# Attention over a paged cache: one load of page numbers for a sequence, later transfers of new values, and another order of two VectorE operations

**Profile.** One profiled execution on the slowest core, in us unless ns is written; L12 is line 12 of the kernel. 1 busy time (PEld: TensorE's weight loads), 2 busy tenths in 40 slices (PEclk: granted clock), 3 DMA queues, 4 the chain that ended last, 5 costly groups with the idle time before them and its releaser, 6 DMA issues. The chain is left out here.

```text
span 3739.2 us, 63743 instructions
## 1 busy us (share of the span) xinstructions
PE 3194.3 (85%) x15256; PEld 2106.1 (56%) x15264; DVE 1549.0 (41%) x3913; ACT 1296.4 (35%) x3015; POOL 1553.2 (42%) x1335
## 2 busy tenths in 40 slices
PE   3689989898999899897888888888888897788887
PEld 2366656565666566565555655555555564455544
DVE  4244434433333343343333333333333343465555
ACT  1234333333433343333333333333333342122221
POOL 7444444444445454454444444444444441010010
PEclk8799999999999999998999999999999999899999
DMA  6533333333333333534333333333333334221110
GB/s 227 201 97 103 103 103 102 103 102 103 102 106 104 102 104 104 168 102 142 99 99 103 93 103 94 102 99 102 101 102 102 102 103 131 82 53 27 41 38 12
DMA packets 416538, 380.26 MB, mean 102 GB/s; under 512 B 83459, under 2 KB 347795, under 8 KB 415156
## 3 DMA queue, kind: packets, MB, share of 16 engines
q1 hardware_dynamic: 364676, 200.64, 18.3%
q0 software_dynamic: 50640, 174.92, 14.6%
q10 hardware_dynamic: 864, 0.63, 0.1%
HBM read 341.75 MB, written 25.85 MB: 98 GB/s over the span
## 5 line engine op out<-in xcount | busy, mean ns | idle before, releaser
L536 DVE CUSTOM_DVE_ANT_0 ps_s<-ps_s,mask 128x544 f32<-128x544 f32 x512 | 374.9, 732 | 1438.2 <-PE ps_s L359 1417.9
L211 POOL DMA_INDIRECT v_sb<-in_v_rows_w,v_row x512 | 496.1, 969 | 934.9 <-PE ps_oT L384 715.6
L358 PE MATMUL ps_s<-k_sb,qT 128*128 128x416 f32 x1024 | 497.5, 570 | 337.7 <-DMA k_sb<-in_kT 259.8
L318 PE MATMUL ps_t<-wqkv,xT 128*128 128x512 f32 x1536 | 725.6, 596 | 6.9 <-DMA xT<-x1T_scratch 6.9
L434 ACT ACTIVATE ps_s<-ps_s,nmax 128x544 f32<-128x544 f32 x512 | 352.4, 688 | 1023.8 <-DVE nmax L536 1023.8
L382 PEld LDWEIGHTS ps_oT<-pT,v_sb 128*128 128x128 f32 x4096 | 534.5, 194 | 175.4 <-issue 175.0
L342 PE MATMUL ps_t<-wo,oT 128*128 128x512 f32 x1024 | 568.5, 642 | 3.5 <-ACT v_raw L429 1.4
L382 PE MATMUL ps_oT<-pT,v_sb 128*128 128x128 f32 x4096 | 546.1, 277 | 0.0
L546 DVE TENSOR_SCALAR p_sb<-ps_s,rinv 128x544 f32<-128x544 f32 x512 | 401.5, 784 | 23.6 <-DVE rinv L543 0.3
L367 PEld LDWEIGHTS ps_pT<-ident_sb,p_sb 128*128 128x128 f32 x2048 | 265.2, 147 | 200.4 <-issue 198.7
L318 PEld LDWEIGHTS ps_t<-wqkv,xT 128*128 128x128 f32 x1536 | 264.9, 192 | 198.2 <-issue 191.0
(11 more groups left out here) (211 smaller groups left out, 3914.2 us busy)
## 6 DMA issues: line engine op xcount, KB each, us to landing
k_sb<-in_kT SPq DMA_DIRECT2D x2048, 64.0 KB
xT<-x1T_scratch POOLq DMA_DIRECT2D x32, 256.0 KB, 4.0
tab<-rope_scratch POOLq DMA_DIRECT2D x32, 256.0 KB, 4.1
v_sb<-in_v_rows_w,v_row POOLq DMA_INDIRECT x512
wo<-in_wo_w POOLq DMA_DIRECT2D x2, 4096.0 KB, 15.7
v_new<-v_raw SPq DMA_DIRECT2D x128, 64.0 KB, 3.1
y_scratch<-y_sb SPq DMA_DIRECT2D x32, 256.0 KB, 2.1
wqkv<-in_wqkv_w SPq DMA_DIRECT2D x6, 1024.0 KB, 12.7
```

Of the source, the lines that this page charges most:

```text
L211: e.indirect_dma_start(out=v_sb[:, b % 2, c, :], out_offset=None, in_=A["v_rows_w"], in_offset=bass.IndirectOffsetOnAxis(ap=v_row[:, b, c: ...
L318: m = e.matmul(ps_t[bank_of(t)][:, :], xT[:, k, :], wqkv[:, k, 512 * t:512 * t + 512], start=k == 0, stop=k == KC - 1)
L358: e.matmul(ps_s[u % 2][:, FROM:512], q, k_sb[:, b % 2, 0:PAGES1, h, :], start=True, stop=True)
L536: e.tensor_tensor_reduce(out=scores(u), in0=scores(u), in1=mask[:, b % 2, :], scale=-SCALE, scalar=3e38, op0=ALU.add, op1=ALU.min, accum_o ...
```

**Old kernel.**

- time, median of three runs: 3740.46 us (3738.46 to 3745.59)
- the profiled execution's own time: 3740.95 us
- its span in the profile: 3739.2 us
- TensorE (PE) busy: 3194.3 us, 85%
- TensorE weight loads (PEld) busy: 2106.1 us, 56%
- VectorE (DVE) busy: 1549.0 us, 41%
- ScalarE (ACT) busy: 1296.4 us, 35%
- GpSimd (POOL) busy: 1553.2 us, 42%
- mean granted TensorE clock: 0.934
- data moved: 380.26 MB, mean 102 GB/s

**Computes.**

```python
q = _rope(_rmsnorm(q, q_norm_w), pos)          # 32 heads of 128
k = _rope(_rmsnorm(k, k_norm_w), pos)          # 8 key heads
kc = k_cache[block_table].reshape(bsz, L, HK, D)   # 16 pages of 32 keys
vc = v_cache[block_table].reshape(bsz, L, HK, D)
k_all = jnp.concatenate([kc, k], axis=1)
v_all = jnp.concatenate([vc, v], axis=1)
scores = jnp.einsum('bqhd,bkhd->bhqk', q, k_all) * SCALE
scores = jnp.where(valid[:, None, None, :], scores, -1e+30)
probs = jax.nn.softmax(scores, axis=-1)
o = jnp.einsum('bhqk,bkhd->bqhd', probs, v_all)
return jnp.einsum('bse,de->bsd', o.reshape(bsz, seqlen, HQ * D), Wo)
```

**Modification.** The sixteen page numbers of a sequence are loaded into SyncE's registers by one instruction. The bound of 0 to 63, which each load had on its own, is applied once, by VectorE, to the whole table in place, and SyncE waits for that. A sequence's transfer of new values is issued one place later in the order of the round, and ahead of the wait for the scores and of the key transfers, not behind them. On VectorE the copy of the turned last keys of one unit comes ahead of normalising the next.

```diff
         def _(e):
             e.dma_start(bt[:, :], A["block_table"]).then_inc(dma_bt, 16)
-            e.wait_ge(dma_bt, 16)
+            e.wait_ge(bt_bounded, 1)
...
             def body(r, half, g):
                 for b in range(GB):
-                    pages = [e.value_load(bt[0:1, bass.ds(g * (GB * NPP) + b * NPP + j, 1)], min_val=0, max_val=PAGES - 1)
-                             for j in range(NPP)]
+                    _, pages = nc.values_load_multi_w_load_instructions(
+                        bt[0:1, bass.ds(g * (GB * NPP) + b * NPP, NPP)], engines=[mybir.EngineType.SP], min_val=0, max_val=PAGES - 1,
+                        skip_runtime_bounds_check_because="VectorE has bounded the page numbers in place")
+                    if b < 3 and not first(r):
+                        load_new(r, b + 1)
+                    if b == 3 and not last(r):
+                        load_new(r + 1, 0)
 
                     wait(e, scored, UNITS * r + HKH * (b - 1))
                     for j, page in enumerate(pages):
                         e.dma_start(k_sb[:, b % 2, j, :, :], A["kT"][bass.ds(page * HALVES + half, 1), :, :, :].rearrange("a d h s -> (a d) h s")).then_inc(dma_k[b % 2], 16)
-                    if b < 2 and not first(r):
-                        load_new(r, b + 2)
...
-                    if b >= 2 and not last(r):
-                        load_new(r + 1, b - 2)
...
-                    if ahead(r, u, 2) is not None:
-                        norm(*ahead(r, u, 2))
                     if ahead(r, u, 1) is not None:
                         copy_pT(*ahead(r, u, 1))
                     if ahead(r, u, 2) is not None:
+                        norm(*ahead(r, u, 2))
+                    if ahead(r, u, 2) is not None:
                         mask_next(*ahead(r, u, 2))
 
+            e.wait_ge(dma_bt, 16)
+            e.tensor_scalar(bt[:, :], bt[:, :], 0, PAGES - 1, ALU.max, ALU.min).then_inc(bt_bounded, 1)
             make_mask(0, 0)
```

More of the change, by code:

```diff
@@ L90, in attention @@
     wo_done, y_copied = sem("wo_done"), sem("y_copied")
-    passed = sem("passed")
+    passed, bt_bounded = sem("passed"), sem("bt_bounded")
     NT = (HQH + 2 * HKH) * D // 512
```

**Estimate beforehand.** The prediction took TensorE to bound the attention stage, losing time to late old keys set by SyncE's queue. Its sum, 3740 - 255 - 125 - 15 + 10, was about 3355 us, lowered to 3345, range 3290 to 3425.

**Effect.** New time over old: 0.8757, so faster.

The changed kernel takes 3274.87 us (3273.73 to 3279.47) against 3739.46 us for the one before in the same comparison: a ratio of 0.8757, interval 0.8748 to 0.8767. The forecast was 3345 us with a range from 3290 to 3425: the direction was right, but the time was 70 us shorter than forecast and lay outside the range.

What follows compares the result with a forecast made beforehand.

Steps and rivals of the forecast that it cites:

- Which stall limits the kernel: TensorE ahead of the score matmul: late keys, set by SyncE's queue; nearly all 259.8 us of waits go.
- The clock: TensorE in the attention stage: full-clock work missing around stalls, 3.5 to 4.5 us a round regained, 110 to 140 us.
- what VectorE's order is worth: VectorE copying the turned last keys before normalising: perhaps 15 of TensorE's 41.4 us of waits for that copy.
- the forecast's way to a slower kernel: Multi-load slower than sixteen loads, and normalising delaying each unit's probabilities by 0.1 us or more: about 3770 us, chance 0.015.
- The small terms: 10 us back for new waits on old-value gathers and GpSimd's rotation; slightly lower, 3345, for late keys within 35.3 us issue.
- its sum: Whole kernel: 3740 - 255 - 125 - 15 + 10, about 3355 us, before going slightly lower to 3345.
- 255 + 125: TensorE's gains in the sum: 255 us from key waits and 125 us from the clock.
- one common effect: SyncE's queue: moved wait for new values and single page load (1 to 4 us) together remove nearly all 259.8 us.

**Why the direction was right and the size wrong.**

**The main cause.** SyncE, which only issues transfers, set the time of the attention stage. Each of 128 sequence passes cost it 10.5 us of loading sixteen page numbers and some 8.6 us of issuing sixteen key transfers, and once a round it also waited for the new values. The keys came late twice a round, and TensorE idled 259.8 us ahead of them. With one load of page numbers in place of sixteen, bounded once by VectorE, and nothing else changed, the kernel took 3375.7 us against 3739.4: 364 us of the 465 us. Taking the bounds off sixteen separate loads gave 300 of these 364. The rest, 101 us, is the new order on VectorE, in which the copy of one unit's turned last keys goes ahead of normalising the next unit. It was worth that only together with the short loads: 3376.5 us without it and 3274.9 us with it, both with the transfers of new values moved, but 3739.4 and 3739.2 us in the kernel before.

**Which stall limits the kernel.** The prediction named late keys, traced them to SyncE's chain of page loads between two batches of transfers, and said that nearly all the waits would go. That was right: in the profile after none of TensorE's waits ends with a key transfer. It took one load as 1 to 4 us; from the end of one batch to the next transfer it is now 1.7 us.

**The clock.** The prediction added 110 to 140 us for matmuls that ran slowly after each stall. That was right as well. In the trace of the kernel before, TensorE around one stall, lines between left out:

```profile
1057.01 1.02 PE L342 MATMUL ps_t<-wo,oT 128*128 128x512 f32 x2
1064.90 0.94 PE L358 MATMUL ps_s<-k_sb,qT 128*128 128x416 f32 x2 [3.91 <-DMA k_sb<-in_kT]
1066.04 1.91 PE L342 MATMUL ps_t<-wo,oT 128*128 128x512 f32 x2
```

After 3.91 us of waiting the same two matmuls take 1.91 us, not 1.02: the granted clock is 0.50 from 1066 to 1068 us, which is 1.2 GHz in place of 2.4, and 1.00 again from 1070 to 1072. The Trainium skill says under "TensorE: Matmul & The Clock Gate", Part 1: The HAM clock gate, that the clock has only these two levels; the ratio of 1.9 agrees. With one load alone TensorE's busy time fell from 3194.3 to 3073.0 us, by 121 us, and the mean of an output matmul from 642 to 596 ns. The idle time for keys fell by 259.8 us and the idle time put down to issue ahead of the scores by 35.3 - 10.4 = 24.9 us. Keys, issue and busy time together are 406 us; that the run gave only 364 is, for the most part, because 37.4 us came back as longer waits for the copy.

**The step that failed: what VectorE's order is worth.** The prediction gave it 15 us, a part of the 41.4 us that the profile before put down to waits for the turned last keys. It is worth 101 us. The row was read as an upper bound, and it was none. While keys were late, the time that TensorE saved ahead of a stall was lost again in the stall. The new order alone, put into the kernel before, showed this: 3739.2 against 3739.4 us, with 39.5 us less waiting for the copy and 41.8 us more waiting for keys. Put in with moved new values but long loads it gave nothing either (3487 against 3481 us).

The waits for the copy also grew as the keys came in time. In the four kernels with the old order and TensorE's waits for keys at 259.8, 78.9, 32.0 and 0 us, those for the copy were 41.4, 54.3, 70.3 and 78.8 us; the last is nearly twice what the profile before had shown, in 145 places in place of 77. In one round of the kernel with one load alone TensorE waited four times for the copy, 1.89 us together, where the round before had two stalls of 3.91 and 4.10 us for keys and one wait of 0.22 us for the copy. That a stall lets VectorE catch up, so that the units behind it don't wait, fits this and was not tested apart.

With the keys on time the new order took these waits, and more. Compared with the changed kernel with the old order put back, the idle time ahead of the scores fell from 88.9 to 12.9 us, 76 us, of which some 11 us came back ahead of the weighing and the turning of rotated heads; busy time fell by 3073.5 - 3042.2 = 31 us. The clock isn't the reason for the latter: the mean granted clock was 0.973 with the old order and 0.970 with the new. The mean of a score matmul fell from 530 to 519 ns, which is 12 of the 31 us; that the rest is overlap lost at each small wait is read from modelled ends and was not tested.

The cause in the loop: normalising waits for the next unit's exponential, and the copy stood behind it though its own input was ready earlier. With the old order the copy started 0.91 us after the keys were turned (median over the units), with the new one 0.04 us. It frees the bank for scores two units on, so it was on TensorE's path. Normalising had room: the forecast's way to a slower kernel was that it would come 0.1 us or more later, and it does, ending 0.22 us later after the exponential, but TensorE's waits for it grew only from 1.1 to 1.7 us.

**The small terms.** The prediction took back 10 us for new waits for gathers of old values and for the rotation on GpSimd, and in the end went 10 us below its sum because some of the 35.3 us put down to issue might be late keys. Both were about right. Waits for the rotation grew from 15.6 to 18.3 us, and 8.8 us of waits put down to issue, in three places, now stand ahead of the weighing; together 11.5 us. The longest is this one:

```profile
1375.65 2.04 PE L383 MATMUL ps_oT<-pT,v_sb 128*128 128x128 f32 x8 [4.89 <-issue]
```

The four gathers (v_sb) for the new round's first sequence were issued from 1354.65 to 1359.46, right behind six transfers of new projection weights of 1 MB each, and the DMA engines were 92% busy from 1340 to 1376. That a late gather ended this wait is inferred; the profile doesn't name it. The issue waits ahead of the scores fell by 26.0 us from before to after.

**Where the 70 us lie.** By the runs, the order gave 101 us for 15 forecast, 86 us more, and keys and clock gave 364 us for 255 + 125 = 380, 16 us less; that shortfall comes with the growth of the copy's waits by 37.4 us, not from keys or clock. By the two profiles alone, waits for keys fell by 259.8 us for 255, waits for the copy by 38.9 for 15, issue waits ahead of the scores by 26.0 for 10 and busy time by 152.1 for 125, and 14 us of new idle time stand against 10.

**Moving the new values.** The prediction gave the move and the single load one common effect. Apart, the move alone gave 258 us (3481.1 us), because it takes SyncE's wait for new values out of its round, until the round is its loads and transfers back to back, 86.3 us. Beside the single load it gives nothing: 3376.5 us with it, 3375.7 without, both with VectorE's old order. SyncE then waits 374.6 and 374.7 us for the new values, so the move takes no wait out there; with the loads short, SyncE has the time for it. Whether it gives something in the final kernel was not run.

**What to carry to other kernels.**

When a stall is removed, waits elsewhere can grow: read the row of a second wait as what is left over under the first, not as a bound, and ask which unit of the loop it stands in. A fix that is worth nothing alone can be worth much after another, so try it again then. An engine that only issues transfers can bound a kernel without being busy in any table; add up the gaps between its transfers over one round and compare them with the round. Put work that frees a buffer ahead of work that only has to be ready later, above all if the latter waits for something.

**What the runs showed of the hardware.**

A bounded load of one number into a register of SyncE took 10.5 / 16 = 0.66 us, an unbounded one 6.5 / 16 = 0.41 us, and the sixteen in one instruction no more than 1.7 us together. The Trainium skill gives a floor of about 600 ns for a `tensor_load`, under "DMA: Bandwidth & Descriptors", Latency and other measured facts. If each separate load here is one of those, this kernel's lie below it: sixteen in a row averaged 0.41 us.

TensorE, 99% busy (791.77 of 800 us), was granted the full clock over 800 us of the changed kernel. In the kernel before, behind a wait of 3.91 us, it was granted half of it from 1066 to 1068 us.
